# Two stage joins reordered, and attention's score products over 75 of 128 rows, in a chain of eight transformer stages

## What was changed

- `heads_tensor`, `heads_scalar`, `heads_vector`, `heads_pool` and `heads_sync` become generators like mamba's: their first round (batch 0 prepared) is issued at the end of stage 1, before the barrier. On SP it stands behind the fetches of stage 1; on DVE behind the last group and ahead of the last five adds; on ACT behind the last group, with the fill after it; on POOL behind the send-backs. POOL's normalisation of batch 0 stands ahead of the last three send-backs.
- The fill of `qs` is gone; that of `ks` covers rows 64 to 95. Only the transfers of pair 8 wait for it. Both score products name the rows 0 to 74. POOL's zero tile is dropped for one that exists, and the attention's buffers are laid out in another order.
- At mamba: the adds of batches 5, 6 and 7 stand at step 30, after the series; POOL's normalisation of batch 0 stands ahead of the gathers of batch 5; that of batch 1 at step 31 in the rounds before the barrier.

```
-LATE_ADDS = (4, 6, 13, 14, 15, 20)
+LATE_ADDS = (4, 6, 13, 30, 30, 30)
...
 def sorted_vector(dve, nc, m, s, f, stage, last_stage):
...
+        if f.heads:
+            f.heads.vector = heads_vector(dve, nc, m, s, f.heads, stage + 1)
+            dve.wait_ge(f.added, f.base.added + len(f.parts[0].batches))
+            next(f.heads.vector)
         for part in f.parts[f.back:]:
             add_part(part)
...
 def sorted_pool(pool, nc, m, s, f, stage):
...
-            if f.state_space and p == 1 and b == part.batches[1]:
+            if f.state_space and p == 2 and b == part.batches[0]:
                 next(f.state_space.pool)
...
         for g in range(len(f.groups)):
+            if f.heads and g == len(f.groups) - 3:
+                normalise(pool, nc, m, s, (0, 0), stage + 1)
             send_back(g)
+        if f.heads:
+            f.heads.pool = heads_pool(pool, nc, m, s, f.heads, stage + 1)
+            next(f.heads.pool)
...
+USED = ONES + 3
+FILLED = 96
...
 def heads_fill(act, m, f):
-    wide = [HALF_ROWS, f.qs_words.shape[1]]
-    act.activation(f.qs_words[P - HALF_ROWS:P, :], m.zeros[P - HALF_ROWS:P, 0:1].to_broadcast(wide), ACT.Copy).then_inc(f.stack_cleared, 1)
-    act.activation(f.ks_words[P - HALF_ROWS:P, :], m.pair[P - HALF_ROWS:P, 0:1].to_broadcast(wide), ACT.Copy).then_inc(f.stack_cleared, 1)
+    wide = [FILLED - HALF_ROWS, f.ks_words.shape[1]]
+    act.activation(f.ks_words[HALF_ROWS:FILLED, :], m.pair[HALF_ROWS:FILLED, 0:1].to_broadcast(wide), ACT.Copy).then_inc(f.stack_cleared, 1)
...
-        pe.matmul(m.bank[bank][:, :], f.qs[:, h, head, tile * P:(tile + 1) * P], f.ks[:, h, head, :],
+        pe.matmul(m.bank[bank][:, :], f.qs[0:USED, h, head, tile * P:(tile + 1) * P], f.ks[0:USED, h, head, :],
...
-        pe.matmul(m.bank[5 + item % SHIFTED_BANKS][:, :], f.ks[:, h, head, tile * P:(tile + 1) * P], f.qs[:, h, head, :],
+        pe.matmul(m.bank[5 + item % SHIFTED_BANKS][:, :], f.ks[0:USED, h, head, tile * P:(tile + 1) * P], f.qs[0:USED, h, head, :],
...
 def heads_scalar(act, nc, m, s, f, stage):
...
-    rounds_unrolled(body)
+    body((0, 0), None, None)
+    heads_fill(act, m, f)
+    yield
+    rounds_unrolled(body, done=1)
...
 def heads_sync(sp, nc, m, s, f, stage):
...
+                        if b[1] == 0 and (pair + 1) * HD > HALF_ROWS:
+                            sp.wait_ge(f.stack_cleared, 2)
...
 def mamba_pool(pool, nc, m, s, f, stage):
...
-            if ahead and ahead[1] and n == 20:
+            if ahead and ahead[1] and n == (20 if now else 31):
                 normalise(pool, nc, m, s, ahead, stage)
```

More of the change, by code:

```diff
@@ L129, in rounds, with rounds_unrolled @@
         straight(r)
-def rounds_unrolled(body, roles=3):
-    for r in range(BATCHES + roles - 1):
+def rounds_unrolled(body, roles=3, done=0):
+    for r in range(done, BATCHES + roles - 1):
         body(*[(0, r - n) if 0 <= r - n < BATCHES else None for n in range(roles)])
@@ L1250, in less @@
         pool.wait_ge(f.less_rests, count(b, 2, half + 1))
-        pool.tensor_tensor(f.less[:, 1, :], f.less_rest[:, :], f.zero[0:HALF_HEADS, :].to_broadcast([HALF_HEADS, S]), ALU.add).then_inc(f.less_middles, 1)
+        pool.tensor_tensor(f.less[:, 1, :], f.less_rest[:, :], m.zeros[0:HALF_HEADS, 0:1].to_broadcast([HALF_HEADS, S]), ALU.add).then_inc(f.less_middles, 1)
         pool.wait_ge(f.less_middles, count(b, 2, half + 1))
@@ L1264, in body @@
             pool.wait_ge(f.ring_read, value + SCORE_BANKS)
-            pool.tensor_tensor(f.part[:, :, 1, :], f.rest[:, :, :], f.zero[:, :].unsqueeze(2).to_broadcast([P, 2, S]), ALU.add).then_inc(f.middles, 1)
+            pool.tensor_tensor(f.part[:, :, 1, :], f.rest[:, :, :], m.zeros[:, 0:1].unsqueeze(2).to_broadcast([P, 2, S]), ALU.add).then_inc(f.middles, 1)
             pool.wait_ge(f.middles, count(new, 1, 1))
@@ L1271, in heads_pool @@
     pool.wait_ge(s.normed, BATCHES * stage + 3)
[L1272 to L1275, removed]
+    pool.memset(f.nothing[:, :], 0.0).then_inc(f.stack_cleared, 1)
+    body((0, 0), None, None)
+    yield
+    rounds_unrolled(body, done=1)
 def heads_sync(sp, nc, m, s, f, stage):
@@ L1310, in body @@
             stack(new, 1)
-    sp.wait_ge(f.stack_cleared, 3)
-    rounds_unrolled(body)
+    body((0, 0), None, None)
+    yield
+    rounds_unrolled(body, done=1)
 DEVIATION = math.sqrt(0.25 * math.pi)
@@ L2173, in experts_plan @@
             f.xs, f.yd = m.rows[f.turn] if f.back else m.xs, m.yd
-            f.fill = heads if HEADS in stages and stages.index(HEADS) == n + 1 else None
+            f.heads = heads if HEADS in stages and stages.index(HEADS) == n + 1 else None
             lanes = BATCHES * TILES * top
@@ L2309, in _ @@
                     sorted_sync(sp, nc, m, s, plans[n][0])
+                if n + 1 < len(stages) and stages[n + 1] == HEADS:
+                    heads.sync = heads_sync(sp, nc, m, s, heads, n + 1)
+                    next(heads.sync)
                 if kind == HEADS:
-                    heads_sync(sp, nc, m, s, heads, n)
+                    next(heads.sync, None)
             last = plans[-1][0]
@@ L2329, in _ @@
                         do(pe)
-                if stages[n] == MAMBA:
+                if stages[n] == HEADS:
+                    next(heads.tensor, None)
+                elif stages[n] == MAMBA:
                     next(mamba.tensor, None)
@@ L2336, in _ @@
                     next(mamba.tensor)
+                if n + 1 < len(stages) and stages[n + 1] == HEADS:
+                    heads.tensor = heads_tensor(pe, nc, m, s, heads, n + 1)
+                    next(heads.tensor)
                 between(pe, n)
@@ L2348, in _ @@
                 arrived(act, stages[n], n)
-                if stages[n] == MAMBA:
+                if stages[n] == HEADS:
+                    next(heads.scalar, None)
+                elif stages[n] == MAMBA:
                     next(mamba.scalar, None)
@@ L2355, in _ @@
                     next(mamba.scalar)
+                if n + 1 < len(stages) and stages[n + 1] == HEADS:
+                    heads.scalar = heads_scalar(act, nc, m, s, heads, n + 1)
+                    next(heads.scalar)
                 between(act, n)
@@ L2373, in _ @@
                     vector(dve, nc, m, s, f, n, n + 1 == len(stages))
+                elif stages[n] == HEADS:
+                    next(heads.vector, None)
                 elif stages[n] == MAMBA:
@@ L2393, in _ @@
                 arrived(pool, stages[n], n)
-                if stages[n] == MAMBA:
+                if stages[n] == HEADS:
+                    next(heads.pool, None)
+                elif stages[n] == MAMBA:
                     next(mamba.pool, None)
@@ L2397, in _ @@
                     run(pool, nc, m, s, f, n)
-                if n + 1 < len(stages) and stages[n + 1] not in (TOP1, TOP2, MAMBA):
+                if n + 1 < len(stages) and stages[n + 1] not in (TOP1, TOP2, MAMBA, HEADS):
                     normalise(pool, nc, m, s, (0, 0), n + 1)
@@ L2403, in _ @@
                     scatter(pool, f.ahead, 0)
+                    pool.wait_ge(s.stage, 4 * (n + 1))
+                elif n + 1 < len(stages) and stages[n + 1] == HEADS:
+                    pool.wait_ge(heads.parted, 1)
+                    credit(pool, s.stage, 1)
                     pool.wait_ge(s.stage, 4 * (n + 1))
```

17 lines of the change are left out of this document (8 added, 9 removed).

## What the kernel has to compute

```
x = x + rwkv(norm(x))              # stage 0
x = x + experts_top1(norm(x))      # stage 1
x = x + attention_16_heads(norm(x))# stage 2
x = x + experts_top1(norm(x))      # stage 3
x = x + laplace_attention(norm(x)) # stage 4
x = x + experts_top2(norm(x))      # stage 5
x = x + mamba(norm(x))             # stage 6
x = x + experts_top2(norm(x))      # stage 7

# stage 2
q, k, v = x @ Wq.T, x @ Wk.T, x @ Wv.T     # 16 heads of 8 channels
attn = softmax(q k^T / sqrt(8)); out = attn @ v
```

## Where the time went without the edit

| | us |
|---|---|
| median of the runs | 2196.28 |
| lowest of the runs | 2196.02 |
| the profiled execution | 2190.83 |
| its span, first to last instruction | 2188.8 |

### Profiler output for the unedited kernel

How to read it: one execution, slowest core, us unless ns; L and a number is a source line. 1 busy time by engine, 2 the same in 40 slices (tenths; PEclk the granted TensorE clock), 3 DMA queues, 4 the chain that set the end, 5 groups by cost and what they waited for, 6 DMA issues and landing times. The chain is left out here.

```text
span 2188.8 us, 28413 instructions
## 1 busy us (share of the span) xinstructions
PE 1633.5 (75%) x8355; PEld 968.6 (44%) x8402; DVE 1663.4 (76%) x3350; ACT 1059.2 (48%) x2010; POOL 1094.1 (50%) x875
## 2 busy tenths in 40 slices
PE   5636955899999996965556963897898898884692
PEld 2226941233333334963346941343444344343691
DVE  6985555888888864557885655999999989998564
ACT  4442650566666674637733641444444444431361
POOL 5635751222222013762227745666666666575776
PEclk8755976899999997987867986898898898896896
DMA  8703225333333301231013620000000000000363
GB/s 253 116 1 55 78 74 61 38 43 43 42 43 45 46 2 35 82 99 38 0 42 97 172 57 22 0 1 1 1 1 0 0 0 0 0 0 16 113 170 100
DMA packets 150618, 108.69 MB, mean 50 GB/s; under 512 B 16744, under 2 KB 141936, under 8 KB 150352
## 3 DMA queue, kind: packets, MB, share of 16 engines
q1 hardware_dynamic: 137296, 80.00, 18.5%
q0 software_dynamic: 13184, 27.06, 4.1%
HBM read 42.97 MB, written 44.38 MB: 40 GB/s over the span
## 5 line engine op out<-in xcount | busy, mean ns | idle before, releaser
L1831 POOL TENSOR_TENSOR m_hc<-m_state,bc 128x512 f32<-128x512 f32 x256 | 377.8, 1476 | 218.1 <-DVE m_state L1765 218.1
L1194 DVE TENSOR_REDUCE maxima<-banks 128x1 f32<-128x512 f32 x512 | 320.4, 681 | 48.0 <-remote 24.1
L1688 ACT ACTIVATE banks<-banks,rates 128x512 f32<-128x512 f32 x256 | 168.8, 661 | 338.3 <-PE banks L1526 337.7
L1150 ACT ACTIVATE h_p<-banks 128x512 f32<-128x512 f32 x512 | 274.7, 596 | 114.0 <-PE banks L1044 112.0
L1765 DVE TENSOR_TENSOR_SCAN m_state<-banks,m_drive 128x512 f32<-128x512 f32 x256 | 310.2, 1212 | 23.3 <-ACT banks L1688 20.9
L432 ACT ACTIVATE hid<-banks,slot 128x128 f32<-128x128 f32 x708 | 211.4, 367 | 142.2 <-PE banks L351 142.2
L351 PE MATMUL banks<-xt,slot 128*128 128x128 f32 x1416 | 218.2, 291 | 23.8 <-issue 19.9
L1036 PE MATMUL banks<-ks,qs 128*128 128x512 bf16 x470 | 190.4, 408 | 41.9 <-DMA qs<-nothing 23.1
L1517 PE MATMUL banks<-high,choose 128*128 128x512 f32 x256 | 148.0, 578 | 83.5 <-POOLq L52 43.0
L359 PE MATMUL banks<-slot,hid 128*128 128x128 f32 x1416 | 206.8, 282 | 0.0
L351 PEld LDWEIGHTS banks<-xt,slot 128*128 128x128 f32 x1416 | 191.1, 203 | 31.5 <-issue 27.7
(11 more groups left out here) (630 smaller groups left out, 3204.7 us busy)
## 6 DMA issues: line engine op xcount, KB each, us to landing
xg<-sorted_x SPq DMA_DIRECT2D x38, 256.0 KB
sorted_y<-ys SPq DMA_DIRECT2D x38, 256.0 KB
qs<-part SPq DMA_DIRECT2D x144, 64.0 KB
ks<-part SPq DMA_DIRECT2D x144, 64.0 KB
sorted_x<-zeros SPq DMA_DIRECT2D x3, 1984.0 KB, 15.6
xg<-rows SPq DMA_DIRECT2D x20, 258.0 KB
t1w<-in_t1w SPq DMA_DIRECT2D x16, 256.0 KB, 5.8
yg<-home SPq DMA_DIRECT2D x16, 256.0 KB
```

The lines of the kernel that those rows point to most:

```text
L1150: act.activation(f.p[:, slot % 2, j, :], m.bank[5 + item % SHIFTED_BANKS][:, :], ACT.Exp, scale=1.0 / math.sqrt(HD)).then_inc(f.exps, 1)
L1194: dve.reduce_max(f.maxima[:, tile, head:head + 1], m.bank[bank][:, :], AX_X).then_inc(f.ring_read, 1)
L1688: act.activation(m.bank[2 + n % 2][:, :], m.bank[2 + n % 2][:, :], ACT.Exp, scale=f.rates[:, col:col + 1]).then_inc(f.decays, 1)
L1831: pool.tensor_tensor(f.hc[:, n % 8, :], f.state[:, n % 4, :], f.bc[:, now[1] % 2, 1, :], ALU.mult).then_inc(f.weighed, 1)
```

## Forecast, written ahead of the run

Dependency chains at the joins into attention and state-space leave nearly everything idle. The profiled 2190.83 us minus 11.5 (first join) and 18.3 (second), rows 0, gives 2161.0; on the median's scale, 5.45 us higher, 2166.5 us, range 2152 to 2185.

## Timing with the edit

Run time went down by 1.3%.

| | before | after |
|---|---|---|
| median of the runs, us | 2196.02 | 2168.47 |
| lowest to highest, us | 2193.01 to 2196.28 | 2160.94 to 2172.19 |
| ratio, 95% interval | | 0.9874 (0.984 to 0.9909) |
| profiled execution, us | 2190.83 | 2172.19 |
| its span, us | 2188.8 | 2170.1 |

By the means of the runs the changed kernel is 27.7 us faster (1.26%), which lies within the 2% that I named; forecast were 2166.5 us. One run of the kernel before, at 3198.2 us, stands far from the others and is left out. The profiled execution of after is the slowest of its four runs, so its trace holds 18.6 us of gain where the means hold 27.7.

A forecast was written before the change was run, and what follows sets the result against it.

The forecast's parts named there:

- first join: Join into attention: moved stacks start at 311.7 instead of 323.31 us; gain 11.5 us, bounds 7 to 13.3.
- stacks to first product ... keep that: First join: from first stacking transfer to first score product stays at 22.4 us.
- Second join: Join into the state-space stage (mamba): earlier gathers and series, first spread product 18.3 us earlier, bounds 14 to 19.3.
- The rule of the Trainium skill that I weighed: Second join: two-port VectorE copies and GpSimd instructions exclude each other; by it transpose 1.2 us late, sum 1.2 us less.
- I take 0: Attention's score products: 75 instead of 128 rows could gain 0 to 5.1 us; taken as 0.
- No row shows a loss: Score products over 75 rows: no profile row shows a loss, none a long run of products over few rows.
- the gain should carry through: Both joins: chains ending in a stage, nothing in the stages waiting for its own time, so total time should gain too.
- signs of being wrong: Late-landing stacks, adds waiting for gathers, attention clock under 0.9 or longer rounds, expert groups before either join growing.
- (1): Rival, chance 0.07: 75-row products lower attention's granted clock; 256 us more if the whole long stretch tips, 2422 us.
- (2): Rival, chance 0.11: first join gives nothing because stacking transfers take 11 us longer to land; 2178.0 us.
- (3): Rival, chance 0.08: second join gives nothing, the last gather or add still holding the barrier; 2184.8 us.
- (4): Rival, chance 0.03: more gain than worked out, with the products' 5.1 us and both best ends; 2158 us.

The follow-up runs named there:

- e10_fetches_landed: Changed kernel, with SP also waiting for stage 1's last fetches to land before issuing the first stacking transfer; 2178.38 us, one run.
- e1_first_join: Changed kernel with its three edits at the second join undone, 75 rows kept; 2183.2 us, ratio 0.9965 to the kernel before.
- e2_second_join: Kernel before with only the three edits at the second join; 2180.24 us, ratio 0.9946.
- e7_rows32: Changed kernel with both score products over rows 0 to 31 only, changing the scores; 2324.89 us (median of three lower runs), ratio 1.063 to the kernel before.
- e11_rows64: Changed kernel with both score products over rows 0 to 63 only, changing the scores; 2212.95 us, ratio 1.0081 to the kernel before.

## Afterwards

### Why the prediction was right, and where it was not

The time was right (2166.5 against 2168.47 us), and so were the two mechanisms: both chains were shortened where the prediction said. That the number came so near is in part luck. The first join gave 4.65 us more than forecast, the second 1.05 less, and the rows, put at nothing, cost 5.3: the three nearly cancel.

**First join.** Its order came as worked out, each step within 1.1 us of the forecast although the last group came 2.1 us later: normalisation to 303.48 (forecast 302.4), fetches to 312.73 (311.7), first stack 312.82 (311.7), fill to 315.28 (315.4), DVE's adds to 318.74 (319.5). The step that failed is "stacks to first product ... keep that": 18.85 us instead of 22.4. The join gained 16.15 us where 11.5 were forecast and 13.3 was the upper bound: 3.5 us of the rest are these transfers, and about 1.1 are the send-backs, which ended 2.7 us behind the last `keep` (306.27 + 0.95 - 304.52) and not 3.8. `e10_fetches_landed` points to the fetch in flight: I had put the stacks behind the fetches, and not asked what a transfer still moving does to those behind it.

**Second join.** 17.25 us for 18.3. The 16 gathers filled POOL's hole, 1.25 us apart or a little more; the adds cost 8.19 us for 8.0. The missing 1.05 us are ACT's: its result for the series came 38.40 us after the last `keep` (1309.82 - 1271.42), before it came after 37.35 (1312.32 - 1274.97); why was not followed up. The rule of the Trainium skill that I weighed (SBUF — State Buffer, Who interferes with whom) asked for a transpose 1.2 us late; it came 11.37 us after the last `keep`, before 11.36. Nothing of that is seen.

**The rows of the contraction.** "I take 0" was wrong in sign: naming 75 rows cost 5.3 us (standard error 1.6). "No row shows a loss" was true, and no argument: a row with a product's length can't show what many such products do to the granted clock.

**The sum.** 33.4 - 5.3 = 28.1 us; 2196.02 - 28.1 = 2167.9, measured 2168.47. The closeness proves little: the joins are read from the slowest of the four executions, whose own gain is 18.6 us, and the sum supposes what the prediction said, that "the gain should carry through". Alone neither join did so: 16.2 us of join became about 8 of time in `e1_first_join`, 18.4 became about 12 in `e2_second_join`. Two of the prediction's own signs of being wrong did appear, a longer round in attention and a last group 2.1 us later before the first join; but that group lies between 301.55 and 303.78 us in the three profiles with the old first join and between 301.55 and 305.72 in those with the new one, so little of the 2.1 us need be the change's.

**The rivals.** (1) is real as a mechanism and much smaller at 75 rows than its price of 256 us: 5 us at 75, and 53 at 64 and about 164 at 32 (differences to the changed kernel, plus 5.3), where the live numbers changed too. I gave as reason against it that the value sums keep all their rows; they do so in `e7_rows32` as well, and did not hold the clock. Eleven rows fewer, with what they carry, would have made the change a loss: `e11_rows64` is slower than the kernel before. (2) and (3) are refuted by the two joins. (4) needed a gain from the rows.

**What stays open.** Each join alone returned less than it gained in its stretch, about 8 of 16.2 us and 12 of 18.4. The rows can explain 5 of the first shortfall. The rest, and why both together with 128 rows give 33 to 35 us, more than the two alone, is not explained; 8 and 4 runs, spread over 15 and 6 us, leave part of it to chance. What the one profiled execution gave back outside attention was not followed up.

### What to carry to other kernels

Rows of zeros in a contraction can be worth their fill (5.3 us here): a product over 32 rows took as long as one over 128 (0.38 us, or 0.63 at the lower level), and a long run of products over 75 rows was granted a lower clock in places, so compare the granted clock by stretch, not the length of one instruction. When work is moved into an idle stretch, ask what else had its hole in the same place: the adds that were moved behind the series had room ahead of it. A join is measured from the last result before it to the first product after it; the whole time mixes in what the stages give back.

### What the hardware did that I had not expected

- The granted clock over 400 to 790 us goes with the rows that the score products name: 1.00, 0.99, 0.85, 0.72 for 128, 75, 64, 32 (at 64 and 32 the numbers in them change too; 75 rows with the joins as before had 1.00). The step between 75 and 64 is far larger than that between 128 and 75. Whether it lies in the number of rows or in a boundary between these two was not tried.
- Stacking transfers issued while the fetch ahead of them was still moving landed in 15.9 to 19.0 us; issued 7.5 us after the first of the fetches, once all had landed, in 21.48; into an idle queue, as before, in 22.0 to 22.4 (three profiles).
- The 24 gathers behind the normalisation were issued mostly 1.25 us apart, and those beside the groups' slot copies 1.25 to 1.57, so the copies cost them little.
